# A four-place pair buffer with a semaphore for each half block, and a last edge block that is not gathered, in a seven-layer graph network kernel

## The edit

In all passes with gathers, a number `EB` = 49 of edge blocks that hold real edges takes the place of `NB` = 50 in the loops over edge blocks. Block 49's rows are not gathered, its skew copies aren't made, and PE's sums of block 49 no longer wait for rows (they read rows that are in the ring already, times one-hot entries that are zero for them). In Update the messages of block 49 are not computed. So that block numbers at the end are plain integers, PE's loop leaves at least four blocks to straight code (`tensor_behind` 4), in Update too.

In Update the pair buffer has four places in place of two, the two new ones in `store_b`, and four semaphores `pair{u}{h}`, one for each half of every second block. POOL waits and gates before each half: for the half's former landing and for PE's transposes of block m - 4 in this half. PE's transposes of a half wait for its 8 gathers alone. SP's waits before it overwrites an index buffer follow the new semaphores, with increments between them.

```diff
+        self.eb = min(self.nb, (edges // P + 1) // ET + 1)
...
+    def has_edges(m):
+        return not isinstance(m, int) or m < EB
...
-        for m in range(min(RB, NB)):
+        for m in range(min(RB, EB)):
             block(m, m, m // 2, m // 4)
-        n = max(NB - RB, 0) // RB
+        n = max(EB - RB, 0) // RB
...
-        def rows_in(self, pe, i, u):
+        def rows_in(self, pe, m, i, u):
+            if not has_edges(m):
+                return
...
-            if self.two_windows or not exists(m):
+            if self.two_windows or not has_edges(m):
                 return
             self.rows_landed(sp, m, i, u)
...
-        tensor_behind = 2
+        tensor_behind = 4
...
-        def pairs(self, u, h):
-            return store_a[h][:, NT * D + u * 512:NT * D + (u + 1) * 512]
+        PAIRS = 4
+        place = 0
+        def pairs(self, k, h):
+            if k < 2:
+                return store_a[h][:, NT * D + k * 512:NT * D + (k + 1) * 512]
+            return store_b[h][:, (k - 2) * 512:(k - 1) * 512]
+
+        def next_index(self, sp, m, i, v):
+            if v % 4 == 2 and exists(m + 6):
+                c = m // 4 if isinstance(m, int) else self.chunk
+                for k in range(2):
+                    for h in range(2):
+                        sp.wait_ge(S(f"pair{k}{h}"), landed(f"pair{k}{h}", i, 2 * HT))
+                        sp.sem_inc(S("copying"), 1)
+                sp.wait_ge(S("ix"), landed("ix", c + 1, self.lists))
+                sp.sem_inc(S("copying"), 1)
+                self.load_index(sp, c + 2)
...
-                if not isinstance(m, int) or m >= 2:
-                    pool.wait_ge(S(f"pair{u}"), landed(f"pair{u}", i - 1, 2 * ET))
-                    for h in range(2):
-                        pool.wait_ge(S(f"mtr{h}"), before(m - 1))
-                gate(pool)
                 for h in range(2):
+                    if not isinstance(m, int) or m >= 2:
+                        pool.wait_ge(S(f"pair{u}{h}"), landed(f"pair{u}{h}", i - 1, 2 * HT))
+                    if not isinstance(m, int) or m >= self.PAIRS:
+                        pool.wait_ge(S(f"mtr{h}"), before(m - (self.PAIRS - 1)))
+                    gate(pool)
                     for t in range(HT):
...
-                                out=self.pairs(u, h)[:, to:to + D], out_offset=None, in_=x3_t,
-                                in_offset=bass.IndirectOffsetOnAxis(ap=ix[:, at:at + 1], axis=0)).then_inc(S(f"pair{u}"), 16)
+                                out=self.pairs(v % self.PAIRS, h)[:, to:to + D], out_offset=None, in_=x3_t,
+                                in_offset=bass.IndirectOffsetOnAxis(ap=ix[:, at:at + 1], axis=0)).then_inc(S(f"pair{u}{h}"), 16)
...
             if kind == "m":
-                pe.wait_ge(S(f"pair{u}"), landed(f"pair{u}", i + 1, 2 * ET))
-                source = self.pairs(u, c)
+                pe.wait_ge(S(f"pair{u}{c}"), landed(f"pair{u}{c}", i + 1, 2 * HT))
+                source = self.pairs((self.place + 2) % self.PAIRS, c)
...
-            both = windows and exists(m + 2)
+            both = windows and has_edges(m + 2)
```

More of the change, by code:

```diff
@@ L66, in build @@
     NB = z.nb
+    EB = z.eb
     def sb(name, shape, dt=F32):
@@ L72, in dram @@
         return nc.dram_tensor(name, shape, dt).ap()
-    sets = [[ctx.enter_context(nc.semaphore(f"set{k}_{i}")) for i in range((78, 66)[k])] for k in range(2)]
+    sets = [[ctx.enter_context(nc.semaphore(f"set{k}_{i}")) for i in range((76, 66)[k])] for k in range(2)]
     names, current = {}, [0]
     soft, base, first = {}, {}, [0]
-    POOL_DMAS = ("wing0", "wing1", "rows0", "rows1", "pair0", "pair1", "g_rows", "g_old", "g_put")
+    POOL_DMAS = ("wing0", "wing1", "rows0", "rows1", "pair00", "pair01", "pair10", "pair11", "g_rows", "g_old", "g_put")
     def kept(name):
@@ L591, in pass_over @@
             for u in range(2):
-                carry(f"rows{u}", 16 * ET * (NB // 2))
+                carry(f"rows{u}", 16 * ET * ((EB + 1 - u) // 2))
             carry("g_rows", 16 * z.etiles)
@@ L667, in gather_pool @@
                     block(it * RB + v, v, it * (RB // 2) + v // 2, it * 2 + v // 4)
-        for m in range((n + 1) * RB, NB):
+        for m in range((n + 1) * RB, EB):
             block(m, m % RB, m // 2, m // 4)
@@ L1019, in collect @@
             if q == 0:
-                self.rows_in(pe, i, u)
+                self.rows_in(pe, m, i, u)
             pe.wait_ge(S(f"hot{q}"), now(m))
@@ L1969, in body @@
                                             out=gathered[h][:, to:to + D], out_offset=None, in_=x3_t,
-                                            in_offset=bass.IndirectOffsetOnAxis(ap=ix[:, at:at + 1], axis=0)).then_inc(S(f"pair{h}"), 16)
+                                            in_offset=bass.IndirectOffsetOnAxis(ap=ix[:, at:at + 1], axis=0)).then_inc(S(f"pair0{h}"), 16)
                         if NB >= RB:
@@ L2017, in body @@
                             for h in range(2):
-                                pe.wait_ge(S(f"pair{h}"), landed(f"pair{h}", m, 2 * HT))
+                                pe.wait_ge(S(f"pair0{h}"), landed(f"pair0{h}", m, 2 * HT))
                                 pe.wait_ge(S(f"ev{h}"), before(m))
@@ L2067, in wait_former @@
                 eng.wait_ge(S(f"u{signal}{s}"), now(m * 2))
-            elif windows and exists(m + 2):
+            elif windows and has_edges(m + 2):
                 eng.wait_ge(S(f"m{signal}{s}"), now(m + 2))
@@ L2132, in messages @@
         def messages(self, ve, m, windows):
-            if windows and exists(m + 2):
+            if windows and has_edges(m + 2):
                 for h in range(2):
@@ L2276, in tensor_loop @@
                 for m in (-2, -1):
+                    self.place = m
                     for h in range(2):
@@ L2284, in tensor_loop @@
                     self.collect(pe, 0, 0, 0, q, self.places(0, q))
-            bodies(pe, lambda m, i, u: self.tensor(pe, m, i, u, windows), by=TURN if windows else 2)
+            n = (NB - 4) // self.PAIRS
+            with pe.Fori(0, n) as it:
+                for v in range(self.PAIRS):
+                    self.place = v
+                    self.tensor(pe, it * self.PAIRS + v, it * (self.PAIRS // 2) + v // 2, v % 2, windows)
+            for m in range(n * self.PAIRS, NB):
+                self.place = m % self.PAIRS
+                self.tensor(pe, m, m // 2, m % 2, windows)
         def tensor(self, pe, m, i, u, windows):
-            both = windows and exists(m + 2)
+            both = windows and has_edges(m + 2)
             if windows:
```

3 lines of the change are left out of this document (2 added, 1 removed).

## The computation

```
L0: three SAGE layers, relu(h @ ws + (segment_sum(h[src], dst) / deg) @ wn + b), widths 64-128-128-64
L1: two GCN layers, segment_sum(norm * (x @ W)[src], dst) with self loops, + b
L2: GIN, h = x + segment_sum(x[src], dst); x + relu(relu(h @ W1 + b1) @ W2 + b2)
L3: messages = mlp(concat(x[src], x[dst], edge_attr))     # 160 -> 128 -> 64
    aggregated = segment_sum(messages, dst)
    mlp(concat(x, aggregated))                            # 128 -> 128 -> 64
```

## The kernel as it stood

| | us |
|---|---|
| median of 3 runs | 5294.28 |
| lowest, highest | 5284.56, 5307.36 |
| profiled execution, its own time | 5311.16 |
| its span, first to last instruction | 5309.10 |

### Its profile

How to read it: one execution, slowest core, us unless ns; L and a number is a source line. 1 busy time by engine, 2 the same in 40 slices (tenths; PEclk the granted TensorE clock), 3 DMA queues, 4 the chain that set the end, 5 groups by cost and what they waited for, 6 DMA issues and landing times. The chain is left out here.

```text
span 5309.1 us, 115745 instructions
## 1 busy us (share of the span) xinstructions
PE 4279.6 (81%) x31425; PEld 3795.4 (71%) x31426; DVE 3330.7 (63%) x6781; ACT 2742.5 (52%) x6904; POOL 3370.3 (63%) x3226
## 2 busy tenths in 40 slices
PE   2999999699999699978999455538888499999997
PEld 1788888588888688878999445436676376676665
DVE  5445544477777488865666567657888355655555
ACT  0455555344444578864444366655666244444444
POOL 1544444187776477747777577747776477777773
PEclk9999999899999899989999666769999799999999
DMA  1677777466666578867778466656777234434443
GB/s 32 203 233 228 227 234 233 152 212 225 215 225 211 180 260 261 261 201 242 270 271 263 145 185 190 183 152 194 216 221 210 73 113 116 120 114 114 119 116 89
DMA packets 447476, 996.32 MB, mean 188 GB/s; under 512 B 159525, under 2 KB 199109, under 8 KB 424936
## 3 DMA queue, kind: packets, MB, share of 16 engines
q1 hardware_dynamic: 344488, 875.66, 48.5%
q0 software_dynamic: 102848, 119.09, 11.7%
HBM read 454.60 MB, written 380.15 MB: 157 GB/s over the span
## 5 line engine op out<-in xcount | busy, mean ns | idle before, releaser
L728 PE MATMUL ps_all<-arena 128*128 x16000 | 2047.0, 288 | 563.6 <-DMA arena<-arena 381.8
L728 PEld LDWEIGHTS ps_all<-arena 128*128 128x128 f32 x16000 | 2013.7, 206 | 633.4 <-issue 633.0
L657 POOL DMA_INDIRECT arena<-n_t,ix_now x800 | 936.1, 1170 | 466.2 <-issue 227.6
L657 POOL DMA_INDIRECT arena<-y_t,ix_now x800 | 827.0, 1034 | 353.8 <-issue 244.1
L657 POOL DMA_INDIRECT arena<-x_rows,ix_now x400 | 381.9, 955 | 452.7 <-PE ps_all L728 307.4
L1087 ACT ACTIVATE arena<-bytes 128x2048 f32<-128x2048 uint8 (+1 forms) x300 | 475.8, 1618 | 301.0 <-DMA bytes<-pairs_d 210.6
L1596 PEld LDWEIGHTS ps_all<-w,tp 128*128 128x128 f32 x4000 | 478.2, 192 | 158.6 <-issue 118.7
L1596 PE MATMUL ps_all<-w,tp 128*128 128x128 f32 x4000 | 496.0, 277 | 70.2 <-ACT store_b L1730 38.9
L2110 POOL DMA_INDIRECT store_a<-x_t,ix_now x400 | 405.2, 1013 | 188.0 <-issue 121.6
L657 POOL DMA_INDIRECT arena<-x_t,ix_now x400 | 396.3, 991 | 190.4 <-issue 124.6
L2110 POOL DMA_INDIRECT store_a<-x_t,ix_dst x400 | 409.1, 1023 | 137.0 <-issue 137.0
(11 more groups left out here) (198 smaller groups left out, 7482.4 us busy)
## 6 DMA issues: line engine op xcount, KB each, us to landing
x_t<-store_a SPq DMA_DIRECT2D x150, 512.0 KB, 3.1
s_t<-store_a SPq DMA_DIRECT2D x50, 1024.0 KB, 3.9
n_t<-store_b SPq DMA_DIRECT2D x50, 1024.0 KB, 6.2
load_a<-s_t SPq DMA_DIRECT2D x50, 1024.0 KB
bytes<-pairs_d SPq DMA_DIRECT2D x100, 512.0 KB, 6.7
y_t<-store_b SPq DMA_DIRECT2D x100, 512.0 KB
load_b<-x_t SPq DMA_DIRECT2D x100, 512.0 KB
arena<-arena SPq DMA_DIRECT2D x150, 192.0 KB
```

Source lines behind the costliest of these rows:

```text
L657: pool.indirect_dma_start(out=slot_rows(at, W, pitch), out_offset=None, in_=table, in_offset=bass.IndirectOffsetOnAxis(ap=ix_now[:, at:at ...
L728: last = pe.matmul(out(j, 2) if wide else out(j, 1), hot, both(rows) if wide else rows, start=(k == 0), stop=(k == n - 1))
```

## On the chip

New time over old: 0.9896, so faster.

| | before | after |
|---|---|---|
| median of the runs, us | 5300.82 (5284.56 to 5310.26, 4 runs) | 5244.74 (5236.44 to 5255.09, 4 runs) |
| profiled execution, us | 5311.16 | 5236.44 |
| its span, us | 5309.1 | 5234.7 |
| POOL's gathers in Update | 800 | 784 |

The ratio is 0.9896, 95% interval 0.9868 to 0.9924: 56 us faster. 34.4 us were forecast, 5259.9 with a range of 5235 to 5285. The time lies in the range and the direction is right, but 22 us of it had no place in the sum, and a gain of 56 us lies outside the 20 to 50 us that the forecast's chance of 0.64 was given to. A second set of runs of the same kernel gave 0.9884 (0.9866 to 0.9903).

A forecast was written before the change was run, and what follows sets the result against it. In the last layer POOL's stream of gathers was taken to set the pace, with PE waiting for it. Gains of 10.9 + 11.0 + 7.1 + 5.4 = 34.4 us, taken from 5294.28, gave 5259.9 us, range 5235 to 5285.

The forecast's parts named there:

- Two places more: Update's pair buffer: no gain, as POOL waits for no free place; bounded above by PE's 97.6 us of pair waits.
- A semaphore for each half block: Update: only lets PE turn a pair's first half earlier, worth 1 us in the tail, between 0 and 2.
- Update's tail: End of the last layer without block 49's gathers and messages: 9.9 us, 10.9 with the half block; ends 7 and 24.3.
- Sage2: Its tail: PE no longer waits 9.25 us for block 49's rows nor runs slow matmuls after; 11.0 us, ends 1.9 and 11.2.
- Gcn1: Its tail: PE's 5.69 us wait for rows and the slow matmuls after it go; 7.1 us, ends 1.9 and 7.6.
- Gcn2: Its tail: SP's load of own_t no longer queues behind block 49's skew copies; 5.4 us, ends 0 and 11.
- Gin, Sage0, Sage1: Their tails: PE takes up block 49's sums without a wait, so 0; up to 3 us in Gin from earlier copies.
- Straight code: PE's loop in five layers gives four bodies to straight code: 0, between -5 and +5 us.
- 1: Rival: slower, as POOL's gathers meet VectorE's multiplies more often in Update; 5321 us, chance 0.06.
- Rival 2: Tails outside Update give nothing, because other inputs end last; only 11 us stay, 5283 us, chance 0.18.
- Rival 3: Gathers left out count in full in Update, Sage2, Gcn1, Gcn2 and Gin: 67 us, 5227 us, chance 0.09.
- 4: Rival: the buffer does act in Update, and PE's 97.6 us of pair waits fall by half; 5211 us, chance 0.03.

The follow-up runs named there:

- e3: The whole change with two places for the pairs in place of four, four semaphores kept: ratio 0.9896.
- e2: The kernel before with only the new pair buffer (four places, four semaphores, waits and gates each half), all 50 blocks gathered: 5291.89 us, ratio 0.9968.
- e10: The whole change with three semaphores for Update's gathers, one for each half of even blocks and one for odd blocks: 5239.90 us, one run.
- e11: The whole change unaltered, measured again on another occasion beside the kernel before: 5244.01 us, ratio 0.9884.
- e1: The whole change without its new buffer (two places, two semaphores, waits and gate once a block), block 49 not gathered: 5274.86 us, ratio 0.9933.
- e4: The whole change with one semaphore for both halves of a block, two in all, waited for once a block: ratio 0.9924.
- e5: The whole change with one semaphore for both halves of a block, two in all, waited for ahead of each half: ratio 0.9912.
- e7: The whole change with Update's four semaphores given one to each of four blocks in turn, waited for once a block: 5246.54 us, ratio 0.9894.
- e12: The kernel before with only PE's straight code lengthened from two to four bodies in five layers, everything gathered: ratio 0.9999.
- e6: The whole change with four semaphores for the gathers of the six layers before Update too: 5239.01 us, ratio 0.9867.

## Afterwards

### Why the prediction was right or wrong, point by point

The time lies in the range, and most of the terms hold, but the number is no proof of the sum: some 12 us of pauses and 12 us of tails had no place in it, both with the same sign, and the range was wide enough for them.

**Two places more, 0: right.** e3 is level with the whole change.

**A semaphore for each half block, 0 beside the half block's 1.0 us: wrong, and the largest single miss, 12 us here and 17 where block 49 is gathered (e2).** The step that failed is in the first part: "19 us above 799x0.30, in a few pauses like the 3.41 us". I counted the pauses and didn't look at where they stand. Every 112 gathers, in each layer, is not chance, and what the engine does at such a place could depend on what the change touches. Its price was inside the upper bound that I gave to the places, but I laid it on the wrong part of the edit and took 0 because POOL waits for no buffer. That argument speaks of waits, and a pause put down to "issue" is none. The half block itself gave nothing in the change: Update's tail is 102.7 us with a semaphore for each half of block 48 (after, e3, e10, e11) and 102.4 without (e1, e4, e5, e7). Only e2's tail, 2.5 us shorter than the seventh pause explains, can hold something of it.

**The wait and gate for each half, 0: right.** Gaps after them are 0.30 us.

**Update's tail, 10.9: right, 9.0 measured.** PE at the end of Update, kernel after:

```profile
5155.71 0.66 PE L1601 MATMUL ps_all<-ident,store_a 128*128 128x128 f32 x4 [3.14 <-DMA store_a<-x_t,ix_dst]
...
5177.44 1.99 PE L735 MATMUL ps_all<-arena 128*128 x16 [1.67 <-DMA arena<-arena]
...
5185.55 1.13 PE L2279 MATMUL ps_all<-tp,wu 128*128 128x512 f32 x2 [1.56 <-ACT tp L2221]
...
5193.85 1.99 PE L735 MATMUL ps_all<-arena 128*128 x16 [1.30 <-DVE load_a L2171]
...
5208.62 1.09 PE L1601 MATMUL ps_all<-ident,load_a 128*128 128x128 f32 x8 [1.11 <-DVE load_a L2171]
```

The second four transposes of block 48 end what its eight did in the earlier trace rows; counted from 5155.71 - 0.74 = 5154.97, body 47's sums come 22.5 us later (22.8 forecast) and body 49's transposes 53.7 (51.0). The 2.7 between are new short waits for ScalarE in the bodies without messages (0.37, 1.56 and 0.74). The body without messages that the forecast took as its pattern, at 5267.78, has none of them, and why these have wasn't looked into.

**Sage2, 11.0: right in its place.** PE at the end of Sage2, after:

```profile
2331.18 1.07 PE L1193 MATMUL ps_all<-ident,store_a 128*128 128x128 f32 x8
2332.08 3.68 PE L735 MATMUL ps_all<-arena 128*128 x32
2335.60 2.00 PE L1199 MATMUL ps_all<-wg,tp 128*128 128x128 f32 x16
2337.44 3.68 PE L735 MATMUL ps_all<-arena 128*128 x32
2340.96 1.04 PE L1193 MATMUL ps_all<-ident,store_a 128*128 128x128 f32 x8
...
2348.32 1.97 PE L1193 MATMUL ps_all<-ident,store_a 128*128 128x128 f32 x8 [4.01 <-DVE store_a L829]
```

The wait of 9.25 us and the slow 5.61 are gone, the 32 matmuls take 3.68. From one set of transposes to the next, 2331.18 to 2340.96, are 9.8 us; before, 2336.77 to 2357.89, 21.1: 11.3 us. The tail counted from POOL's gather is only 8.8 us shorter between these two profiles (7.8 in the table's means), because PE stood further behind POOL when it came there: 26.1 us after the first gather of block 48, against 23.4. The wait of 4.01 at the end isn't new; the kernel before has it at 2365.26, with 4.02.

**Gcn1, 7.1: right, 8.4 measured.** No wait for rows in its tail, 32 matmuls in 3.68 us (PE, kernel after):

```profile
2906.49 1.06 PE L1193 MATMUL ps_all<-ident,tmp 128*128 128x128 f32 x8
2907.39 3.68 PE L735 MATMUL ps_all<-arena 128*128 x32
```

**Gcn2, 5.4: right, 7.7 measured.** SP issues the load right behind the store, but VectorE's wait is halved, not gone (SP's queue, then VectorE, kernel after):

```profile
3484.91 0.38 SPq L930 DMA_DIRECT2D x_t<-store_a  x1
3485.38 0.38 SPq L850 DMA_DIRECT2D load_b<-own_t  x1
...
3489.14 1.29 DVE L1463 TENSOR_TENSOR tp<-ps_all,deg 128x512 f32<-128x512 f32 x2 [2.65 <-DMA load_b<-own_t]
```

The load lands within 3489.14 - 3485.38 = 3.8 us of its issue.

**Gin, Sage0, Sage1, 0: wrong, 5.1, 2.8 and 5.9.** The step asked who waits for block 49. It didn't ask what the fetch does to transfers beside it; the 3 us allowed in Gin name just this, and it was 5. In Sage0 the kernel before has PE waiting 1.58 us for skewed copies of block 48, and no kernel without the fetch has a wait of PE above 1.4 us in that tail. In Sage1 the trace of before points to the same: ScalarE, then PE near the end of that layer,

```profile
1728.11 1.91 ACT L1052 ACTIVATE bytes<-arena 128x2048 uint8<-128x2048 f32 x1 [3.16 <-DMA pairs_d<-bytes]
```

```profile
1730.56 3.78 PE L1596 MATMUL ps_all<-w,tq 128*128 128x128 f32 x16 [4.03 <-ACT tq L1868]
```

A store that lands late holds ScalarE, this holds PE for 4 us, and PE then runs at the lower clock (16 matmuls in 3.78 us at a granted 0.50, elsewhere 1.95). The two other kernels with the fetch have the same wait, 3.85 us in e12 and 3.69 in e2; the longest wait for `tq` of the kernel after is 0.94. That the fetch delays the store was not tested by itself.

**Straight code, 0: right** (e12).

**The rivals.** 1 did not happen: with the busy time at 781.4 us for 768 gathers, 1.017 us each (before 1.018), meetings with VectorE cost as much as before. The gather at 4286.41 of e4, shown above, took 1.40 us and not 0.94; it began during the first of these two multiplies with both inputs in SBUF (VectorE, e4):

```profile
4286.31 1.28 DVE L2197 TENSOR_TENSOR tmp<-tmp,load_b 128x512 f32<-128x512 f32 x2
```

That first multiply ended at 4287.00, and the gather 0.81 us later. So it is throughout Update: the 45 gathers of the kernel after that began during a multiply of `norm_out` took 1.36 us and ended 0.82 us behind it (medians), while 37 that began during `tmp<-ps_all,bu2r`, with one input in PSUM, took 0.94. Where the Trainium skill, page "SBUF — State Buffer", section "Who interferes with whom", has a GpSimd instruction that reads SBUF blocked until a VectorE instruction with two inputs in SBUF ends, the traces go on agreeing.

Rival 2 fell with e1 and with the tails. Rival 3 too: not the whole stream counted, 46.7 us and not 67. 4 had its sign right, with 12 us in place of 49, and for another reason than buffers. The 56 us lie between the forecast and rival 3.

**The signs that it named.** POOL has no wait for mtr, and its mean gather is 1.017 us, as said. But a block takes POOL 1015.4 / 48 = 21.2 us, below the 21.3 to 21.6 announced, because the pauses are gone, and new waits do stand in Update's tail, those for ScalarE. The others than the four layers were to stay within 2 us, and three didn't. PE's work a block, "some 18 us", is 990.6 / 50 = 19.8 by the earlier trace rows: POOL is the slower of the two by less than the text says.

**What remains open.** The tails give 46.7 us by profiles, while the three kernels with two semaphores average a ratio of 0.9923, 41 us. Their six layers before Update are, up to block 48, some 5 us longer in the profiles than those of the fetched kernels, in Sage2 and Gin, and in Gin single profiles range from 508 to 524 us; I take it for chance and haven't shown it. And the runs show that the number of semaphores matters, not why.

### What to carry to other kernels

Idle time put down to "issue" isn't a constant: print the long gaps of an engine with their index, and if they come at a fixed distance, ask what is being counted. When gathers from POOL run back to back, give them more than two completion semaphores in rotation and look whether the periodic gaps go; it pays only in layers where POOL sets the pace. Work left out is worth its waits, and also what its transfers cost those beside them.

### What the runs showed of the hardware

POOL's indirect gathers of 128 rows stop for 1.5 to 6.5 us ahead of every 112th gather of a layer (113, 225, 337 and so on) as long as their completions go to two semaphores, whatever they count (8 or 16 gathers for one wait), whichever waits stand between and wherever the rows go; all kernels of this study with two semaphores in a layer show it. With three or four semaphores in rotation the 784 to 800 gathers of Update run without, and with four the 392 of Sage2, Gcn1 and Gcn2. In Sage0, Sage1 and Gin of e6 gaps of 1.5 to 2.1 us stayed, 104 gathers apart (217 and 321, in Sage0 113 too), so the rule isn't complete. The fixed distance looks like a store of transfers that fills up; this is a guess that no run tests. The Trainium skill, page "DMA: Bandwidth & Descriptors", section "SWDGE vs HWDGE vs iDMA", says that GpSimd writes its descriptors into rings in SBUF, which the DMA engines drain; that fits a distance counted in gathers, but no page and no run here tells what the number of semaphores has to do with it.

A gather that begins while VectorE works on two inputs in SBUF ends 0.82 us behind that VectorE instruction; one that begins beside an instruction with an input in PSUM takes its usual 0.94 (medians in Update, kernel after).
